# Stacking keys and queries per 512 columns, with new engine orders, in a fused attention and mixture-of-experts kernel

## The diff under test

Before, four transfers copy all of q (one per head and part) once the last block of q is split, and then four copy all of k. All eight count on one semaphore, for which the first scores of a half wait. After it, each block of 512 columns (q0, q1, k0, k1) is copied by four transfers of its own as soon as it is split, and counts on its own semaphore. The first scores of a half wait for all four semaphores. The bytes are the same, in sixteen transfers per half where there were eight. The projections of q and k now all stand ahead of those of v (k1, q0, q1, k0), and the order tables of all engines are new. The additions at the end of the kernel keep their order.

```diff
-stacked = sem("stacked")
+stacked = {name: sem(f"stacked_{name}") for name in ("q0", "q1", "k0", "k1")}
...
 PE_ORDER = read("""
-    Mwqkv T15.0- S4 T0.0 T0.1 Mk1 V6.0- S5 T1.0 Mq0 S6 T2.0 T2.1 V6.1- S7 V6.2- Mk0 T3.0 V7.0- S8 T4.0
-    T4.1 Mv1 S9 V0.0 T5.0 S10 Mq1 T6.0 S11 V0.1 T6.1 V0.2 Mt1 T7.0 S12 V1.0 T8.0 V2.0 T8.1 Mo1- V2.1
-    T9.0 S13 Mv0 S14 T10.0 T10.1 V3.0 Mo0- V3.1 T11.0 T12.0 S15 S0+ T12.1 S1+ T13.0 Mt0 V4.0 T14.0 T14.1
-    S2+ S3+ Mwo V4.1 V5.0 V5.1""")
+    T15.0- S4 T0.0 T0.1 Mwqkv V6.0- V6.1- T1.0 V6.2- Mk1 T2.0 T2.1 S5 Mq0 S6 V7.0- T3.0 V0.0 S7 T4.0 Mq1
+    S8 S9 T4.1 V0.1 V0.2 Mk0 T5.0 S10 T6.0 Mv0 S11 V1.0 T6.1 Mo1- T7.0 T8.0 S12 V2.0 T8.1 Mo0- V2.1 T9.0
+    S13 S14 T10.0 T10.1 Mv1 V3.0 V3.1 T11.0 S15 S0+ T12.0 T12.1 V4.0 S1+ V4.1 Mwo T13.0 T14.0 S2+ Mt0
+    T14.1 V5.0 S3+ V5.1 Mt1""")
 ACT_ORDER = read("""
-    H15.0- Cwqkv E3 H0.0 H0.1 Ck1 E4 H1.0 Cq0 E5 H2.0 H2.1 E6 Z2- Ck0 H3.0 E7 Z3- H4.0 H4.1 E8 Cv1 H5.0
-    E9 Cq1 H6.0 Y1- E10 H6.1 H7.0 Ct1 Y0- H8.0 E11 H8.1 E12 H9.0 Z0 E13 Cv0 H10.0 H10.1 E14 H11.0 H12.0
-    E15 Z1 H12.1 H13.0 E0+ Ct0 E1+ H14.0 H14.1 Cwo E2+""")
+    Ct1- E3 H0.0 H0.1 Cwqkv E4 H1.0 Z2- Ck1 H2.0 H2.1 Y1- Cq0 E5 Z3- H3.0 E6 E7 Cq1 H4.0 H4.1 E8 Y0- Ck0
+    H5.0 E9 H6.0 Cv0 H6.1 E10 H7.0 E11 H8.0 H8.1 E12 H9.0 Z0 E13 H10.0 H10.1 E14 H11.0 Z1 Cv1 E15 H12.0
+    H12.1 E0+ Cwo H13.0 E1+ H14.0 Ct0 H14.1 E2+ H15.0""")
 DVE_ORDER = read("""
-    L14.1- X3 L15.0- Cwqkv R2 X4 R3 L0.0 Ck1 L0.1 X5 L1.0 Cq0 X6 L2.0 R4 X7 L2.1 Z2- L3.0 Ck0 R5 X8 L4.0
-    R6 L4.1 X9 R7 R8 L5.0 X10 R9 Cq1 L6.0 X11 Z3- L6.1 R10 L7.0 Ct1 X12 L8.0 Co1- R11 R12 L8.1 X13 L9.0
-    Z0 X14 L10.0 L10.1 R13 Co0- R14 L11.0 X15 L12.0 X0+ L12.1 L13.0 Z1 X1+ R15 R0+ Ct0 X2+ Cwo R1+ L14.0""")
+    L15.0- R1 Ct1- X4 R2 L0.0 Cwqkv L0.1 R3 R4 L1.0 Z2- Ck1 X5 L2.0 L2.1 X6 Cq0 X7 Z3- R5 R6 L3.0 X8 Cq1
+    L4.0 X9 R7 L4.1 Ck0 X10 R8 L5.0 L6.0 L6.1 X11 Co1- R9 R10 L7.0 X12 L8.0 Co0- L8.1 R11 R12 X13 L9.0
+    X14 L10.0 R13 Z0 R14 L10.1 X15 L11.0 X0+ L12.0 L12.1 R15 X1+ Z1 Cwo R0+ L13.0 X2+ Ct0 L14.0 L14.1
+    X3+""")
 POOL_ORDER = read("""
-    N1 N2 N3 K1 N4 N5 N6 K0 N7 N8 Z1- N9 N10 Z0- N11 N12 N13 N14 N15 N0+""")
-
-MISC_ORDER = ["wqkv", "k1", "q0", "k0", "v1", "q1", "t1", "o1", "v0", "o0", "t0", "wo"]
+    N1 N2 N3 N4 K1 Z1- N5 N6 N7 Z0- N8 K0 N9 N10 N11 N12 N13 N14 N15 N0+""")
+
+MISC_ORDER = ["wqkv", "k1", "q0", "q1", "k0", "v0", "o1", "o0", "v1", "wo", "t0", "t1"]
 OUTS = [int(n[1]) for n in MISC_ORDER if n[0] == "o"]
+TURN_AT = {"wo": [1, 0]}
+TURN_LATE = []
+TURNS = [(b, j) for b in range(BATCH) for j in OUTS]
 PROJ = [[n for n in MISC_ORDER if n[0] != "o" and n != skipped] for skipped in ("wqkv", "wo")]
...
     def stack(p, b):
 
         before, made = (p, 0) if b == 1 else (p - 1, 1)
-        wait(sp, *part_done(before, made, last_of("q", before)))
-        for h in range(2):
-            rows = slice(DH * h, DH * (h + 1))
-            for part in range(2):
-                sp.dma_start(q_st[b][h][DH * part:DH * (part + 1), :].bitcast(F32),
-                             q_parts[rows, part, :].bitcast(F32)).then_inc(stacked, 16)
-        wait(sp, *part_done(before, made, last_of("k", before)))
-        for h in range(2):
-            rows = slice(DH * h, DH * (h + 1))
-            for copy in range(2):
-                sp.dma_start(k_st[b][h][DH * copy:DH * (copy + 1), :, :].bitcast(F32),
-                             k_parts[rows, :, :].bitcast(F32)).then_inc(stacked, 16)
+        for name in MISC_ORDER:
+            if name[0] not in "qk":
+                continue
+            cols = slice(int(name[1]) * BLK, (int(name[1]) + 1) * BLK)
+            wait(sp, *part_done(before, made, name))
+            for h in range(2):
+                rows = slice(DH * h, DH * (h + 1))
+                for half in range(2):
+                    dst = slice(DH * half, DH * (half + 1))
+                    if name[0] == "q":
+                        sp.dma_start(q_st[b][h][dst, cols].bitcast(F32), q_parts[rows, half, cols].bitcast(F32)).then_inc(stacked[name], 16)
+                    else:
+                        sp.dma_start(k_st[b][h][dst, :, cols].bitcast(F32), k_parts[rows, :, cols].bitcast(F32)).then_inc(stacked[name], 16)
...
         if name[0] == "q" and not (isinstance(p, int) and p < 0):
-            act.wait_ge(stacked, 16 * STACKS * (2 * p + b + 1))
+            act.wait_ge(stacked[name], 64 * (2 * p + b + 1))
...
         if name[0] in POOLED and not (isinstance(p, int) and p < 0):
-            dve.wait_ge(stacked, 16 * STACKS * (2 * p + b + 1))
+            dve.wait_ge(stacked[name], 64 * (2 * p + b + 1))
...
     def scores(p, n):
 
         half, (h, i) = n // UPH, UNITS[n % UPH]
-        if n % UPH == 0:
-            pe.wait_ge(stacked, 16 * STACKS * (2 * p + half + 1))
+        seen = {u[1] // TPB for u in UNITS[:n % UPH]}
+        for c in range(i // TPB + 1):
+            if n % UPH == 0:
+                pe.wait_ge(stacked[f"k{c}"], 64 * (2 * p + half + 1))
+                pe.wait_ge(stacked[f"q{c}"], 64 * (2 * p + half + 1))
         wait(pe, exp_done, unit_count(p, n) - 2)
```

More of the change, by code:

```diff
@@ L269, in bass_layernorm_causal_attention_plus_moe_kernel @@
         BLOCKS = [1, 0]
-        TURNS = [(b, j) for b in range(BATCH) for j in BLOCKS]
-        STACKS = 8
         POOLED = "k"
@@ L1039, in iteration @@
             def iteration(p):
-                last = isinstance(p, int) and p == PAIRS - 1
                 for kind, arg, at, b, live in steps(DVE_ORDER, p):
-                    if kind == "C" and not live and last and b == 1 and at == p and arg == "wo":
-                        for j in BLOCKS:
+                    if kind == "C" and not live and isinstance(at, int) and (at, b) == (PAIRS - 1, 1):
+                        for j in TURN_AT.get(arg, []):
                             add_x(0, j)
@@ L1066, in _ @@
             iteration(PAIRS)
-            for j in BLOCKS:
+            for j in TURN_LATE:
+                add_x(0, j)
+            for j in OUTS:
                 add_x(1, j)
@@ L1288, in iteration @@
             def iteration(p):
-                last = isinstance(p, int) and p == PAIRS - 1
                 last_misc[:] = [bank_read(at, b, arg) for kind, arg, at, b, live in steps(PE_ORDER, p - 1) if kind == "M" and live][-1:]
                 for kind, arg, at, b, live in steps(PE_ORDER, p):
-                    if kind == "M" and not live and last and b == 1 and at == p and arg == "wo":
-                        for j in BLOCKS:
+                    if kind == "M" and not live and isinstance(at, int) and (at, b) == (PAIRS - 1, 1):
+                        for j in TURN_AT.get(arg, []):
                             turn_sum(0, j)
@@ L1315, in _ @@
             iteration(PAIRS)
-            for j in BLOCKS:
+            for j in TURN_LATE:
+                turn_sum(0, j)
+            for j in OUTS:
                 turn_sum(1, j)
```

## What the kernel has to compute

```python
xn = _layernorm(x)
# attention: 16 heads of 64
K = einsum('bpd,ihd->biph', xn, W_K); Q = einsum('bpd,ihd->biph', xn, W_Q); V = einsum('bpd,ihd->biph', xn, W_V)
scores = where(tril, einsum('biph,biqh->biqp', K, Q), -1e10)
z = einsum('biph,biqp->biqh', V, softmax(scores / sqrt(64)))
attn = einsum('bqf,df->bqd', z_flat, W_O)
# experts: each token goes to its 2 best of 9
gate = silu(einsum('th,ehi->tei', xf, Wg)); hidden = gate * einsum('th,ehi->tei', xf, Wu)
ffn = einsum('tei,eih,te->th', hidden, Wd, cw)
return x + attn + ffn
```

## Where the time went without the edit

| what | before |
|---|---|
| median of 3 runs | 858.43 us |
| profiled execution, own time | 858.34 us |
| its span in the trace | 856.5 us |
| TensorE (PE) busy | 724.6 us, 85% |
| VectorE (DVE) busy | 625.2 us, 73% |
| ScalarE (ACT) busy | 566.1 us, 66% |
| GpSimd (POOL) busy | 505.2 us, 59% |
| hardware DMA queue, share of 16 engines | 63.08 MB, 32.4% |
| chain that ended last, largest parts | PE 54%, DMA 16%, DMA issue on SyncE (SPq) 13% |
| mean granted TensorE clock | 0.917 |

### Profiler output for the unedited kernel

The page is one execution under the profiler, slowest core; times in us unless marked ns, Lnnn a source line. Parts: engine busy times, 40 slices in busy tenths (PEclk is TensorE's granted clock), DMA queues, the critical chain, the costliest instruction groups (busy, mean ns, idle before and its releaser), DMA issues.

```text
span 856.5 us, 16740 instructions
## 1 busy us (share of the span) xinstructions
PE 724.6 (85%) x4753; PEld 627.1 (73%) x4753; DVE 625.2 (73%) x1373; ACT 566.1 (66%) x1311; POOL 505.2 (59%) x515
## 2 busy tenths in 40 slices
PE   4549999798989797979798988989897979797975
PEld 4448999577778686868677777778786868686864
DVE  8857776486869685968686868776777768686763
ACT  4625555475858594868585858676777767676751
POOL 6873442387976373637373737373736464669792
PEclk9759999798989898999998989998989998999897
DMA  7445222152524252425150516060607060607001
GB/s 211 123 99 128 62 57 45 28 121 52 121 59 106 47 115 42 105 45 117 39 132 18 131 25 142 8 151 5 147 3 156 0 147 3 147 10 160 13 13 52
DMA packets 35479, 68.29 MB, mean 80 GB/s; under 512 B 5264, under 2 KB 26096, under 8 KB 31344
## 3 DMA queue, kind: packets, MB, share of 16 engines
q1 hardware_dynamic: 33136, 63.08, 32.4%
q0 software_dynamic: 2304, 4.72, 2.4%
HBM read 12.73 MB, written 4.72 MB: 20 GB/s over the span
## 4 chain that ended last, share of the span: by engine, by line
PE 54%; DMA 16%; SPq 13%; DVE 8%; POOL 3%; issue 3%; ACT 2%; ACTq 0%; DVEq 0%
DMA k_st<-k_parts 16%; PE ps_big L1210 15%; PE ps_mid L1223 9%; SPq L453 8%; SPq L447 5%; PE ps_z L1242 3%; PE ps_z L1243 3%; PE ps_big L1156 2%; PE ps_misc L1074 2%; PE ps_misc L1076 2%; PE ps_misc L1075 2%; PE ps_z L1177 2%; PE ps_z L1178 2%; POOL probs L593 2%; PE ps_big L1158 2%
## 5 line engine op out<-in xcount | busy, mean ns | idle before, releaser
L593 POOL TENSOR_TENSOR probs<-probs,rden 128x1024 f32<-128x1024 f32 (+7 forms) x256 | 291.3, 1149 | 244.3 <-DVE rden L1003 243.1
L1210 PE MATMUL ps_big<-k_st,q_st 128*128 128x512 f32 (+2 forms) x768 | 232.7, 409 | 71.6 <-DMA k_st<-k_parts 65.7
L998 DVE TENSOR_REDUCE neg_max<-ps_big 128x1 f32<-128x1024 f32 (+7 forms) x256 | 191.9, 750 | 117.8 <-PE ps_big L1210 116.6
L765 ACT ACTIVATE pT_hi<-ps_mid 128x512 fp32r<-128x512 f32 (+3 forms) x384 | 178.7, 489 | 149.8 <-PE ps_mid L1223 144.5
L1014 DVE TENSOR_TENSOR pT_lo<-ps_mid,pT_hi 128x512 fp32r<-128x512 f32 (+3 forms) x384 | 208.2, 550 | 34.8 <-ACT pT_hi L765 33.2
L752 ACT ACTIVATE probs<-ps_big,neg_max 128x1024 f32<-128x1024 f32 (+7 forms) x256 | 189.9, 742 | 27.2 <-DVE neg_max L998 23.7
L1223 PE MATMUL ps_mid<-ident,probs 128*128 128x128 f32 x1152 | 184.8, 284 | 11.2 <-POOL probs L593 9.4
L1210 PEld LDWEIGHTS ps_big<-k_st,q_st 128*128 128x128 f32 x768 | 131.6, 211 | 81.8 <-issue 61.0
L1223 PEld LDWEIGHTS ps_mid<-ident,probs 128*128 128x128 f32 x1152 | 142.6, 147 | 26.5 <-POOL probs L593 13.9
L1242 PE MATMUL ps_z<-pT_hi,v_st 128*128 128x256 f32 x448 | 122.3, 301 | 0.2 <-DVE pT_lo L1014 0.2
L1243 PE MATMUL ps_z<-pT_lo,v_st 128*128 128x256 f32 x448 | 115.6, 286 | 0.0
(11 more groups left out here) (199 smaller groups left out, 1283.2 us busy)
## 6 DMA issues: line engine op xcount, KB each, us to landing
k_st<-k_parts SPq DMA_DIRECT2D x64, 512.0 KB
q_st<-q_parts SPq DMA_DIRECT2D x64, 256.0 KB
y_dram<-y_sb SPq DMA_DIRECT2D x40, 64.0 KB
raw_gu<-in_L_ffn_Wg_dram SPq DMA_DIRECT2D x9, 176.0 KB, 2.4
raw_gu<-in_L_ffn_Wu_dram SPq DMA_DIRECT2D x9, 176.0 KB, 3.1
raw_d<-in_L_ffn_Wd_dram SPq DMA_DIRECT2D x9, 128.0 KB, 2.7
res<-in_L_attn_x_dram SPq DMA_DIRECT2D x4, 256.0 KB, 3.7
xn_dram<-xn SPq DMA_DIRECT2D x4, 256.0 KB, 2.7
```

The source lines that it names most:

```text
L593: pool.tensor_tensor(rows, rows, col.to_broadcast([P, width]), ALU.mult).then_inc(normed, 1)
L765: nc.scalar.activation(pT_hi[:, t:t + 2 * tiles - 1:2, :], ps_mid[:, bank, 0:tiles * P].rearrange("p (t q) -> p t q", t=tiles), ACT.Copy). ...
L998: nc.vector.tensor_reduce(neg_max[:, n:n + 1], ps_big[:, n % 2, off:off + width], AX_X, ALU.max, negate=True).then_inc(max_done, 1)
L1210: ins = nc.tensor.matmul(ps_big[:, n % 2, c0:c1], w, k_st[half][h][:, part, c0 - off:c1 - off], start=part == 0 and not masked, stop=part ...
```

## Forecast, written ahead of the run

TensorE was taken to bound the attention, with one hole per half: 4.4 + 1.6 = 6.0 us in 15 halves, at most 90 us, giving 768 us. Keeping about three quarters, 68 us, gave 790 us, range 770 to 822.

## Measured

Run time went down by 10.5%.

The changed kernel takes 768.56 us, the median of 4 runs (767.91 to 769.04), against 858.53 us for the kernel before on the same chip. The ratio is 0.895, with a 95% interval of 0.8935 to 0.8966: 90.0 us less. The span of the profiled execution is 765.9 us, with a mean granted clock of 0.964 where it was 0.917. TensorE is busy 696.1 us (91%), VectorE 633.2 (83%), ScalarE 566.3 (74%), GpSimd 507.8 (66%).

The account below looks back on a forecast made before the run.

Parts of the forecast that it names:

- the hole bounds the half: Attention halves: TensorE bounds them, busy except for one idle hole each before the first scores, waiting for stacked keys.
- 4.4 us of waiting and 1.6 us of slow clock: Start of each half: 4.4 us idle for stacked keys, then 3.8 us at clock 0.57 costing 1.6 us; 6.0 us together.
- the forecast ceiling: Attention: removing 6.0 us in each of 15 halves gains at most 90 us, which gives 768 us.
- keys come about 11 us after their projection: k0 before a half: 5.7 us for 1 MB, two for the start, about three for the split; ready some 11 us later.
- 12 us of room: New order table: k0's projection has roughly 12 us of TensorE work between it and the next half.
- a quarter of the 90 us would be lost: Shortened half: DVE 86% and ACT 83% busy is tight for four-engine chains, so about three quarters, 68 us, is kept.
- the low end: Whole kernel: the fastest time in the predicted range, 770 us.
- the fear: Shortened half of about 36.8 us: DVE at 86% and ACT at 83% busy are tight for chains through four engines.
- the new tables might cost 1 us in each half: Order tables of the attention loop: in the slower case they add 1 us of waits per half.
- that way to a slower end: Each half: sixteen issues keep SyncE longer, k0 splits late behind GpSimd scalings, the hole stays, tables add 1 us; 874 us.
- the forecast of 874 us: Whole kernel: the time if the hole stays as it is and the new tables add 1 us of waits per half.

## Looking back

### Why the gain of 90 us came, and why 790 us was too high

**The main cause.** Before, all eight transfers of stacked keys and queries, 3 MB, were issued behind the last split of a half, and TensorE waited for them 4.4 us in each of 15 halves, then ran at a low clock. With stacking by block only k0's 1 MB is left behind the last split, and that wait fell from 65.7 to 3.6 us. With this part of the change alone, all orders as before, the kernel took 759.8 us; with the new orders alone, transfers as before, 864.71 us, against 858.7. With the same sixteen transfers issued only behind the last split it took 926.6 us, in one run. The early issue is the whole gain; the new orders take about 8.8 us of it back.

**That the hole bounds the half: right. That it costs 4.4 us of waiting and 1.6 us of slow clock, at most 90 us in all: too little.** The prediction took the slow clock from one stretch of 3.8 us at clock 0.57. That was one of the four short ones among fifteen; behind the next hole the clock stayed at 0.53 for 6.8 us, which cost 3.1 us, and the prediction's own row of that half, 42.80 us at clock 0.92, said as much. Over the fifteen holes the slow clock cost TensorE about 35 us by an estimate from the rows, 2.3 us each, not 24. With the wait of 65.7 us that makes about 100 us, and with the orders as before 98.9 us came back: TensorE's busy time in the attention fell by 38.0 us and its idle time by 64.0 us in that trace, which is of the fastest run. The full change gained 90.0 us, exactly the forecast ceiling, by luck: it is 98.9 us for the early transfers less 8.8 us for the new orders.

**That keys come about 11 us after their projection, with 12 us of room: right in the sums, with two terms off.** The last product for k0 ends at 508.1 us and its transfers begin at 513.13, 5.0 us later where about three were expected, because GpSimd takes the split of k0 only at 511.82, behind a split of z and a scaling. The transfers then need 6.3 us where 7.7 were expected (5.7 for the bytes and two for the start). That is 11.3 us, and the scores come for the keys 12.8 us after the projection, at about 520.9 us. The two errors cancelled. About 1.5 us of room are left in such a half; four of the fifteen halves still wait, 3.6 us in all.

**That a quarter of the 90 us would be lost, since 86% of VectorE and 83% of ScalarE are tight for chains through four engines: wrong.** This is the step that failed. It alone made 768 us into 790, and put the low end at 770, 1.4 us above the result. The price of the hole, too low by some 10 us, erred the same way: at the full price of about 100 us, the changed kernel lost a tenth, and the kernel with the orders as before next to nothing. The busy shares were read rightly, but no row showed that they cost time, and one spoke against it: between the holes of the kernel before, TensorE was busy 20.80 of 20.80 us with VectorE at 18.83, 91%. What the fear named is real but smaller. Relieved of 14 us of TensorE's work, the changed kernel got only 3.3 us faster (765.21 us), so other engines help to set its pace. With the old orders the same relief gave 11.1 us (748.65 against 759.8 us), so there TensorE set most of it, and 13.4 us of added copies on VectorE cost 2.7 us, within the noise. The loss thus belongs to the new orders, some 9 us of 99, and not to the load of the engines as such. Which part of the new orders costs it is not shown.

**That the new tables might cost 1 us in each half: the size was near, the rest of that way to a slower end was not.** They cost about 8.8 / 15 = 0.6 us in each half, and k0 was indeed split late behind work on GpSimd. But the hole did not stay, so the forecast of 874 us never came near. Sixteen issues do keep SyncE longer, 3.41 + 6.15 + 3.46 = 13.0 us in a half by its timeline, where eight took 3.11 + 6.57 = 9.7 us, but only k0's 3.46 us stand behind the last split.

**How far TensorE is from its limit.** In the changed kernel it shows busy for 35.37 of 35.76 us, yet its weight loads for 30.47 us, 85%. The Trainium skill, "Perfetto Trace Analysis", section "Identifying the Most-Contended Engine", says that TensorE's matmul busy share does not show how near it is to its limit, and that the share of weight loads is one of two better measures. This case agrees: with TensorE at 99% busy in both, 14 us less work gave 3.3 us with the new orders and 11.1 us with the old.

### What to carry to other kernels

When a batch of transfers ends a stage, look at what could have been sent earlier: here five sixths of the bytes were ready before the last split (all but q1), and sending each block when it was ready gave 98.9 us with no other edit. Where the rows show the busiest engine at full speed between the holes, with the others at the load they would have to carry, take the hole at its full price, and discount only for what a row shows. Read the slow clock behind several holes, not one: here holes of nearly the same length were followed by stretches of 3.8 and 6.8 us. Run a change of transfers and a change of orders apart: here one gave all of the gain and the other cost a tenth of it.

### What the runs showed of the hardware

VectorE's rounding of a k block, a copy of 128x512 elements of float32 from SBUF to SBUF, has a median of 0.42 us in the kernel with the old orders and 0.83 us in the changed one (15.33 and 27.18 us for 30 of them). It is slow where a scaling on GpSimd is running. The changed kernel, VectorE's timeline and then GpSimd's:

```profile
508.84 0.67 DVE L829 CAST k_parts<-part_raw 128x512 fp32r<-128x512 f32 x1 [0.41 <-ACT part_raw L665]
```

```profile
508.19 1.04 POOL L596 TENSOR_TENSOR probs<-probs,rden 128x512 f32<-128x512 f32 x1 [1.15 <-DVE rden L1006]
```

And the kernel with the old orders and stacking by block, where GpSimd is idle from 493.91 to 495.40 us:

```profile
494.83 0.42 DVE L827 CAST k_parts<-part_raw 128x512 fp32r<-128x512 f32 x1
```

```profile
492.44 1.47 POOL L594 TENSOR_TENSOR probs<-probs,rden 128x768 f32<-128x768 f32 x1 [1.96 <-DVE rden L1004]
495.40 0.83 POOL L594 TENSOR_TENSOR probs<-probs,rden 128x384 f32<-128x384 f32 x1 [1.50 <-DVE rden L1004]
```

The slow copy ends at 509.51 us, 0.28 us after the scaling that it overlaps (509.23). The Trainium skill, "SBUF — State Buffer", section "Who interferes with whom", says that such a copy can take a pair of ports that VectorE shares with GpSimd, and that the later of the two then waits until the earlier is done. These rows agree: the copy that began beside a running scaling took 0.25 us more and ended soon after it. In the changed kernel all 24 of these copies between 240 and 660 us begin beside a running scaling, take 0.67 to 1.04 us, and end 0.27 to 0.29 us after it. That the new orders place both roundings beside GpSimd's work is seen in the rows; that it costs the kernel time is not shown, as 12.7 us more of such copies at the old places cost 2.7 us.
